# First feed-forward layer of a decoder: rows sorted by expert and computed in 62 float32 pages, in place of all experts for all tokens

**Profile.** One profiled execution on the slowest core, in us unless ns is written; L12 is line 12 of the kernel. 1 busy time (PEld: TensorE's weight loads), 2 busy tenths in 40 slices (PEclk: granted clock), 3 DMA queues, 4 the chain that ended last, 5 costly groups with the idle time before them and its releaser, 6 DMA issues. The chain is left out here.

```text
span 1956.1 us, 47247 instructions
## 1 busy us (share of the span) xinstructions
PE 1868.1 (96%) x14720; PEld 1558.8 (80%) x14720; DVE 1464.1 (75%) x3571; ACT 1256.3 (64%) x2204; POOL 925.3 (47%) x903
## 2 busy tenths in 40 slices
PE   7999999779999999999999799999988999999998
PEld 6888888658888877888878588888876777777776
DVE  3999999867777777777676477777776777777776
ACT  3777777556666666666665477787865665665664
POOL 4444444225555555565555332323223555555555
PEclk9999999879999999999999799999988999999999
DMA  2333343410000001000001133333441011001000
GB/s 81 95 98 98 95 101 93 132 52 17 17 17 17 17 16 33 16 17 17 16 11 57 39 93 97 96 99 94 101 117 43 18 33 34 21 27 32 22 21 22
DMA packets 136848, 103.77 MB, mean 53 GB/s; under 512 B 11041, under 2 KB 127265, under 8 KB 136097
## 3 DMA queue, kind: packets, MB, share of 16 engines
q1 hardware_dynamic: 136736, 102.48, 19.7%
HBM read 52.11 MB, written 16.78 MB: 35 GB/s over the span
## 5 line engine op out<-in xcount | busy, mean ns | idle before, releaser
L1437 POOL TENSOR_TENSOR ff_hl<-probs,ff_hh 128x512 fp32r<-128x512 f32 x320 | 415.6, 1299 | 446.6 <-ACT ff_hh L1127 446.6
L1118 ACT ACTIVATE probs<-bank,bgu 128x512 f32<-128x512 f32 x272 | 187.2, 688 | 180.6 <-PE bank L993 177.6
L1127 ACT CAST ff_hh<-probs 128x512 fp32r<-128x512 f32 x320 | 197.2, 616 | 108.1 <-DVE probs L1331 56.2
L376 PE MATMUL bank<-qk,wd 128*128 128x256 f32 x1024 | 193.2, 312 | 21.3 <-DVE qk L622 8.0
L1437 POOL TENSOR_TENSOR kstage<-probs,kstage 128x512 fp32r<-128x512 f32 x128 | 165.9, 1296 | 66.9 <-ACT kstage L1127 66.7
L991 PE MATMUL bank<-ff_xTh,wg 128*128 128x512 f32 x448 | 188.3, 420 | 0.4
L1013 PE MATMUL bank<-ff_combT,sel 128*128 128x512 f32 x416 | 171.0, 411 | 9.2 <-DVE probs L1331 7.4
L376 PEld LDWEIGHTS bank<-qk,wd 128*128 128x128 f32 x1024 | 142.7, 196 | 44.5 <-issue 18.6
L992 PE MATMUL bank<-ff_xTl,wg 128*128 128x512 f32 x448 | 177.9, 397 | 0.0
L992 PE MATMUL bank<-ff_xTl,wu 128*128 128x512 f32 x448 | 177.8, 397 | 0.0
L991 PE MATMUL bank<-ff_xTh,wu 128*128 128x512 f32 x448 | 177.4, 396 | 0.0
(11 more groups left out here) (160 smaller groups left out, 4612.1 us busy)
## 6 DMA issues: line engine op xcount, KB each, us to landing
kst<-kstage SPq DMA_DIRECT2D x256, 128.0 KB, 2.3
ctx<-in_ctx SPq DMA_DIRECT2D x64, 128.0 KB, 2.2
x<-xnew SPq DMA_DIRECT2D x64, 128.0 KB, 1.9
ff_x<-x SPq DMA_DIRECT2D x32, 256.0 KB, 3.1
ff_xres<-x SPq DMA_DIRECT2D x32, 256.0 KB, 3.3
x<-in_x SPq DMA_DIRECT2D x32, 128.0 KB, 2.3
xres<-in_x SPq DMA_DIRECT2D x32, 128.0 KB, 2.2
x<-ff_xnew SPq DMA_DIRECT2D x16, 256.0 KB, 2.4
```

The costliest lines, as they stand in the source:

```text
L376: last = nc.tensor.matmul(out, mem.stack[:, i, part, 2 * (n % 2) + jj, :], mem.qk[:, part, i * AN:(i + 1) * AN], start=(part == 0), stop=( ...
L1118: nc.scalar.activation(activated[:, n], gate_ps[n], act_fn, bias=mem.bgu[:, 0, b:b + 1])\
L1127: nc.scalar.copy(hh[b % LAG], hid[:, n]).then_inc(h_hi, 1)
L1437: nc.gpsimd.tensor_tensor(hl[b % LAG], hid[:, n], hh[b % LAG].bitcast(F32), ALU.subtract).then_inc(h_lo, 1)
```

**Timings so far.**

- median of three runs: 1954.61 us
- profiled execution, its own time: 1957.94 us
- span in its trace: 1956.1 us
- TensorE matmul busy: 1868.1 us (96%)
- VectorE busy: 1464.1 us (75%)
- ScalarE busy: 1256.3 us (64%)
- GpSimd busy: 925.3 us (47%)
- mean granted TensorE clock: 0.977

**Task.**

```python
x = x + attention_0(layernorm(x), ctx)          # x1
xt = layernorm(x).reshape(-1, 128)              # (8192, 128)
scores = softmax(xt @ gate_w.T)                 # 15 experts
topk_w, topk_idx = top_k(scores, 3)
topk_w = topk_w / (sum(topk_w) + 1e-20)
h = einsum('td,efd->etf', xt, fc1_w) + fc1_b    # each expert: 128 -> 2 x 128
a = gelu(h[..., 128:]) * h[..., :128] * geglu_mult
yexp = einsum('etf,edf->etd', a, fc2_w) + fc2_b
y = sum over the three chosen experts of topk_w * yexp
ys = the same form with the shared weights, 2 blocks of 128, no weight per token
x = x + y + ys                                  # x2
x = x + attention_1(layernorm(x), ctx)          # x3
x = x + ffn_1(layernorm(x))                     # 16 experts, two per token, and a shared part
```

**Change tried.** The first feed-forward layer becomes two passes. The first (`expert_sort`) normalises each group of 512 tokens, computes the shared blocks and the residual to x2, and routes: products with a triangular matrix and with ones give each token its place among those of its expert, and twelve indirect transfers per group scatter the normalised rows to a DRAM tensor with a region per expert. The second (`expert_pages`) runs over 62 pages of 512 rows of one expert: it reads the page's first row and its expert from a table made on the chip, loads rows and weights, and computes gate, up and down in plain float32 (one product each), without the router's weight. In attention 2, six indirect transfers per pair of tiles gather the three results of each token, VectorE adds them to x2 with the router's weights before the layer norm, the sum is stored and loaded again as the residual, and ScalarE normalises in place of GpSimd. The products of the shared blocks are plain float32 too.

```diff
+KTOP = TOPK[0]
+REGION = TOK + FN
+PAGES = (TOK * KTOP + EXPERTS[0] * (FN - 1)) // FN
...
+        def keep_sum(h):
+            at_least(sp, summed, sums_all(h, 1, 1))
+            stand_alone(sp, mem)
+            sp.dma_start(group_of(rt, h), mem.x[:, h.u]).then_inc(kept[h.u], 16)
...
+        def normalise(h):
+            at_least(act, biases_set, sums_all(h, 1, 1))
+
+            at_least(act, tr_done, h.times(1, -1))
+            for t in range(AT):
+                last = nc.scalar.activation(mem.xn[:, h.u, t, :], mem.x[:, h.u, t, :], ACT.Identity,
+                                            bias=mem.ln_bias[:, t:t + 1], scale=mem.rstd[:, t:t + 1])
+            last.then_inc(xn_ready, 1)
...
+        def sum_parts(h):
+            at_least(dve, x_loaded[h.u], h.loads(1))
+            at_least(dve, gathered[h.u], sums(h, 16 * AT * KTOP, 16 * AT * KTOP))
+            for k in range(KTOP):
+                if k:
+                    dve.wait_ge(sum_chain, sums_all(h, KTOP - 1, k))
+                for t in range(AT):
+                    col = t * KTOP + k
+                    last = nc.vector.scalar_tensor_tensor(mem.x[:, h.u, t, :], mem.parts[:, h.u, t, k, :],
+                                                          mem.weight_now[:, h.u, col:col + 1], mem.x[:, h.u, t, :],
+                                                          ALU.mult, ALU.add)
+                last.then_inc(sum_chain if k < KTOP - 1 else summed, 1)
...
+        def gather(h):
+            pool.wait_ge(chosen, sums_all(h, 1, 1))
+            stand_alone(pool, mem)
+            for t in range(AT):
+                for k in range(KTOP):
+                    col = t * KTOP + k
+                    nc.gpsimd.indirect_dma_start(
+                        out=mem.parts[:, h.u, t, k, :], out_offset=None, in_=dram["paged"],
+                        in_offset=bass.IndirectOffsetOnAxis(ap=mem.slot_now[:, h.u, col:col + 1], axis=0))\
+                        .then_inc(gathered[h.u], 16)
...
+def expert_sort(nc, ctx, held, mem, dram, x_dram, out_dram, x_stored):
...
+        def rank(h):
+            pe.wait_ge(marks_ready, h + 1)
+            if h:
+                pe.wait_ge(place, PLACE * (h - 1) + 1)
+            flat = marks[:].rearrange("p t e -> p (t e)")
+            nc.tensor.matmul(rank_ps[:, :], tri[:], flat, start=True, stop=False)
+            for n in range(1, FT + 1):
+                last = nc.tensor.matmul(rank_ps[:, n * NE:], ones[:], flat[:, 0:(FT + 1 - n) * NE],
+                                        start=False, stop=n == FT)
+            last.then_inc(ranks_done, 1)
...
+        def gate_up(g, b):
+            pe.wait_ge(xT_ready, g + 1)
+            if g:
+                pe.wait_ge(act_done, 2 * (g - 1) + b + 1)
+            nc.tensor.matmul(gate_ps[b], wsh[:, b, 0, :], xT[g % 2][:], start=True, stop=True).then_inc(gate_done, 1)
+            if g:
+                pe.wait_ge(hidden, 2 * (g - 1) + b + 1)
+            nc.tensor.matmul(up_ps[b], wsh[:, b, 1, :], xT[g % 2][:], start=True, stop=True).then_inc(up_done, 1)
+
+        def down(g):
+            if g:
+                pe.wait_ge(yT_ready, g)
+            for b in range(2):
+                pe.wait_ge(hidden, 2 * g + b + 1)
+                last = nc.tensor.matmul(y0[:, :], wsh[:, b, 2, :], hid[:, b], start=b == 0, stop=b == 1)
+            last.then_inc(down_done, 1)
+
+        def back_y(g):
+            pe.wait_ge(yT_ready, g + 1)
+            if g:
+                pe.wait_ge(added, g)
+            for t in range(FT):
+                last = nc.tensor.transpose(tail[:, t * P:(t + 1) * P], yT[:, t * P:(t + 1) * P], mem.ident[:])
+            last.then_inc(y_back, 1)
...
+        logits(0)
+        for g in range(FG):
+            more = g + 1 < FG
+            if g == 0:
+                rank(0)
+            if more:
+                transpose_x(g + 1)
+            gate_up(g, 0)
+            gate_up(g, 1)
+            if more:
+                logits(g + 1)
+            down(g)
+            if more:
+                rank(g + 1)
+            back_y(g)
...
+        def route_scores(h):
+            raw = logit_ps[:, :].rearrange("p (t e) -> p t e", t=FT)[:, :, 0:ne]
+            dve.wait_ge(logits_done, h + 1)
+            nc.vector.tensor_reduce(zmax[:], raw, AX.X, ALU.max).then_inc(route, 1)
+            dve.wait_ge(route, ROUTE * h + 1)
+            if h:
+                dve.wait_ge(route_exp, h)
+            nc.vector.tensor_tensor(z[:, :, 0:ne], raw, rows(zmax[:].unsqueeze(2), ne), ALU.subtract).then_inc(route, 1)
+
+        def route_top(h):
+            dve.wait_ge(route_exp, h + 1)
+            for t in range(FT):
+                nc.vector.max(top[:, t, :], pexp[:, t, :])
+            nc.vector.tensor_reduce(psum[:], pexp[:, :, 0:ne], AX.X, ALU.add).then_inc(route, 1)
+            dve.wait_ge(route, ROUTE * h + 3)
+            for t in range(FT):
+                nc.vector.max_index(idx[:, t, :], top[:, t, :], pexp[:, t, :])
+            nc.vector.reciprocal(psum[:], psum[:]).then_inc(route, 1)
+
+        def route_marks(h):
+            which = mem.which[:, h]
+            dve.wait_ge(route, ROUTE * h + 4)
+            nc.vector.tensor_copy(which, idx[:, :, 0:KTOP])
+            nc.vector.tensor_tensor(top[:, :, 0:KTOP], top[:, :, 0:KTOP], rows(psum[:].unsqueeze(2), KTOP), ALU.mult)\
+                .then_inc(route, 1)
+            dve.wait_ge(route, ROUTE * h + 5)
+            for k in range(KTOP):
+                nc.vector.tensor_tensor(onehot[:, :, k, :], mem.iota[:].unsqueeze(1).to_broadcast([P, FT, NE]),
+                                        rows(which[:, :, k:k + 1], NE), ALU.is_equal)
+            nc.vector.tensor_reduce(wsum[:], top[:, :, 0:KTOP], AX.X, ALU.add).then_inc(route, 1)
+            dve.wait_ge(route, ROUTE * h + 6)
+            nc.vector.tensor_tensor(pair[:], onehot[:, :, 0, :], onehot[:, :, 1, :], ALU.add)
+            nc.vector.tensor_scalar(wsum[:], wsum[:], 1e-20, None, ALU.add).then_inc(route, 1)
+            dve.wait_ge(route, ROUTE * h + 7)
+            if h:
+                dve.wait_ge(ranks_done, h)
+            nc.vector.tensor_tensor(marks[:, 0:FT, :], pair[:], onehot[:, :, 2, :], ALU.add).then_inc(marks_ready, 1)
+            nc.vector.reciprocal(wsum[:], wsum[:]).then_inc(route, 1)
+            dve.wait_ge(route, ROUTE * h + 8)
+            nc.vector.tensor_tensor(mem.weight[:, h], top[:, :, 0:KTOP], rows(wsum[:].unsqueeze(2), KTOP), ALU.mult)\
+                .then_inc(route, 1)
+
+        def place_rows(h):
+            here = rank_ps[:, 0:FT * NE].rearrange("p (t e) -> p t e", t=FT)
+            dve.wait_ge(ranks_done, h + 1)
+            if h:
+                dve.wait_ge(place, PLACE * h)
+            nc.vector.tensor_tensor(ranks[:], here, mem.base[:, h % 2, :].unsqueeze(1).to_broadcast([P, FT, NE]), ALU.add)
+            nc.vector.tensor_tensor(mem.base[:, (h + 1) % 2, :], rank_ps[:, FT * NE:], mem.base[:, h % 2, :], ALU.add)\
+                .then_inc(place, 1)
+            dve.wait_ge(place, PLACE * h + 1)
+            for k in range(KTOP):
+                last = nc.vector.tensor_tensor(spots[:, :, k, :], onehot[:, :, k, :], ranks[:], ALU.mult)
+            last.then_inc(place, 1)
+            dve.wait_ge(place, PLACE * h + 2)
+            nc.vector.tensor_reduce(mem.pos[:, h], spots[:], AX.X, ALU.add).then_inc(place, 1)
+            dve.wait_ge(place, PLACE * h + 3)
+            if h >= RING:
+                dve.wait_ge(scattered[h % RING], 16 * FT * KTOP * (h // RING))
+            nc.vector.tensor_copy(posu[:, h % RING, :], mem.pos[:, h].rearrange("p t k -> p (t k)")).then_inc(pos_ready, 1)
...
+        route_scores(0)
+        route_top(0)
+        route_marks(0)
+        place_rows(0)
+        for g in range(FG):
+            more = g + 1 < FG
+            multiply(g, 0)
+            if g + 2 < FG:
+                statistics(g + 2)
+            multiply(g, 1)
+            if more:
+                route_scores(g + 1)
+                route_top(g + 1)
+                route_marks(g + 1)
+            if g + 2 < FG:
+                normalise(g + 2)
+            if more:
+                place_rows(g + 1)
+            add_residual(g)
...
+        for g in range(FG):
+            pool.wait_ge(pos_ready, g + 1)
+            pool.wait_ge(xn_ready, g + 1)
+            for t in range(FT):
+                if t == 1 and g + 2 < FG:
+                    scales(g + 2)
+                for k in range(KTOP):
+                    col = t * KTOP + k
+                    nc.gpsimd.indirect_dma_start(
+                        out=dram["sorted"], in_=xn[:, g % RING, t, :], in_offset=None,
+                        out_offset=bass.IndirectOffsetOnAxis(ap=posu[:, g % RING, col:col + 1], axis=0))\
+                        .then_inc(scattered[g % RING], 16)
...
+def expert_pages(nc, ctx, held, mem, dram, sort_done):
...
+        def load(n):
+            if n >= RING:
+                sp.wait_ge(xT_done, n - RING + 1)
```

(244 more changed lines are left out.)

334 lines of the change are left out of this document (325 added, 9 removed).

**Predicted.** The prediction took TensorE to bound the first feed-forward stage; sort 264, pages 242, seams 35 and attention 2 32 us make 573 in place of 675, plus a little for weight preparation: 1,845 us, range 1,755 to 1,985.

**Effect.** New time over old: 1.067, so slower.

The changed kernel takes 2084.16 us (median of four runs, 2079.82 to 2090.67) against 1953.42 us for the kernel before in the same comparison: 1.067 times as long, with an interval of 1.0645 to 1.0697. That is slower, and outside the range of 1,755 to 1,985 us.

A forecast was written before the change was run, and what follows sets the result against it.

The forecast's parts named there:

- The first feed-forward stage was bound by TensorE, and dropping twelve of fifteen experts saves its time: First feed-forward stage: TensorE busy throughout, sixteen groups about 675 us; twelve of fifteen routed blocks per token go.
- A page costs what TensorE needs, 3.9 us, 242 us for 62 pages: Page pass: three products and eight transposes take about 3.9 us on TensorE, ScalarE and VectorE stay below; 242 us.
- Attention 2 loses 1 us per pair of tiles: Attention 2: six gathers and six scaled additions, normalisation moved to ScalarE, add 1 us to about 10.9 us; 32 us.
- The sort takes 16.5 us per group, 264 us: Sorting pass: VectorE needs 14 to 15 us per group, scatters hide at 0.8 us or need 19 us at twice that.
- It ends slower if an indirect transfer holds GpSimd for some 2 us: Sort then 25 us per group (+136 us), attention 2 about 14 us per pair (+70 us): 2,050 us; slower 0.14.
- The sum: Whole kernel: 264 + 242 + 35 + 32 = 573 us in place of 675, about 102 us less: 1,845 us.
- a little: First feed-forward stage: a small unpriced extra gain from weight preparation that goes, on top of about 102 us.
- The two seams: Drained seams, last scatter and page table, then last page, first gather and sum: 35 us together.
- the 0.95 us estimated from two products of 256 columns: TensorE in the pages: one plain float32 product of 512 columns about 0.95 us, as two of 256 lasted 1.12 us.

**Why the forecast of a gain was wrong.**

The kernel became slower, 2084 us against 1953 us, because two closed loops of waits set the pace of its new stages, and not any engine's work. With the page rows loaded one page earlier it took 1897 us, with the gathers of attention 2 issued around the root instead of behind it 1994 us, and with both 1812 us, which is 7.3% faster than before the change. Neither edit takes work away.

- **The first feed-forward stage was bound by TensorE, and dropping twelve of fifteen experts saves its time: right as to the work.** TensorE's busy time fell from 1868 to 1637 us, and with both loops opened the kernel is 143 us faster than before.
- **A page costs what TensorE needs, 3.9 us, 242 us for 62 pages: this step failed.** The page's work was priced well: TensorE is busy 3.67 us in a page at full clock, and with the rows loaded earlier a page took 3.63 us. But as written a page took 6.72 us, because the load of a page's rows stood behind the store of a finished page in SyncE's program. That store waits for turning back and copy, and the load's rows open the next turn: 2.8 us from its issue to the transposes that need them, and 1.1 us from the store's issue to its own. The forecast compared engines by their busy time and never asked what the load was queued behind. Four buffers looked like three pages of lead; the transposes run two pages ahead and the results return one page late, which uses up all three. (6.72 - 3.9) x 62 is 175 us.
- **Attention 2 loses 1 us per pair of tiles: this step failed too.** A pair went from 10.9 to 14.9 us. The forecast put six gathers on an engine that was 28% busy and six sums on one that was 76% busy, which fits by share. In the order written they follow one another: gathers 7.3 us, landing 2.4 us, sum and statistics 3 us, the root 0.7 us, the choice of the next rows 1.1 us, and then the next gathers. With three gathers ahead of the root a pair took 11.95 us, so the added work itself costs at most 1.0 us per pair, which is what was forecast. (14.9 - 10.9 - 1.0) x 32 is 96 us.
- **The sort takes 16.5 us per group, 264 us: right in size, with some luck.** It took from the first scatter (394.7 us) to the last (654 us) 259 us, 16.2 us per group. Twelve scatters of 0.97 us with 0.30 us between them and a root of 1.04 us are 16.3 us: GpSimd sets it. The forecast had no price for a scatter and took a value between 0.8 us, where VectorE would set the pace with 14 to 15 us, and twice that, where GpSimd would need 19 us; measured were 1.27 us with the gap.
- **It ends slower if an indirect transfer holds GpSimd for some 2 us: the wrong way to the right side.** It holds it for 0.97 us. The kernel was slower for a reason that the forecast hadn't named.
- **The sum.** 1845 us as forecast, plus 175 us for the pages and 96 us for attention 2, is 2116 us; measured were 2084 us. Of the 32 us between, some 23 lie at the start of the stage, where the forecast had credited only "a little" for weight preparation: the first product of its first block starts at 416.9 us in the kernel before, where the splitting of the weights and the spreading of the router's weights come first, and at 393.7 us in the changed one. No run tested this, and the remaining 9 us weren't separated. The two seams were priced well: 5 us from the last scatter to the first page's transposes and 29 us from the last page's to the first normalisation of attention 2, against 35.

The two loops are shown to be closed by changes of a single link. Shortening the page's loop by 0.6 us (no table read before the load) took 26 us off the kernel, and taking one gather of 1.26 us out of a pair, with VectorE's work left as it was, took off 43 us, where 32 pairs x 1.26 us are 40 us; the pair itself fell by 1.19 us. The first was less than 62 x 0.6 = 37 us because the clock fell more often: pages at a granted clock of 1.00 went from 6.5 to 5.9 us, the 0.6 us that the link lost, but 22 pages in place of 17 took over 7 us, nearly all at a clock of 0.6 to 0.8.

TensorE's clock fell as well, but it is the smaller part. In the changed kernel's pages the granted clock is 1.00 or nearly so in most pages and 0.62 to 0.83 in 15 of the 61 turns, and such a page takes 7.4 to 8.3 us in place of 6.5; as the mean is 6.72, the lower clock costs some 0.2 us per page and the loop 2.9 us. In attention 2 the clock was 0.91. With the loops opened it was 1.00 in the pages (rows loaded earlier) and 1.00 in attention 2 (both edits). The Trainium skill (TensorE: Matmul & The Clock Gate, "What's actually happening") knows two levels, 1.2 and 2.4 GHz; means of 0.62 within one page agree with a page partly at the lower one. The same page ("HAM oscillation — how this bites in real kernels") tells of a loop that computes for a short while and waits for a transfer on each turn, and whose clock falls each time; here it fell on some turns only, in this trace on about every fourth.

From the end of the last gather's issue to the sum it is 2.4 us. This is near what the Trainium skill (DMA: Bandwidth & Descriptors, "Anatomy of one DMA — SWDGE (gpsimd) path") states, a fixed cost of about 2 us for such a transfer, most of it completion. Counted from the start of its issue, a gather takes 3.3 us to land (median of 192), of which GpSimd's own 0.96 us are a part.

**What to carry to other kernels.**

When a stage is rewritten, price it twice: by the work of its busiest engine, and by the longest closed loop of waits, followed through the program order of each queue (load behind store, gather behind root). A ring of buffers gives lead only if the load isn't issued behind something that ends late; count the lead from the last thing ahead of it in its queue to its first reader. When no engine is busy and the DMA engines are at a third, change the order before the work.

**What the runs showed of the hardware.**

- An indirect transfer of 128 rows of 512 bytes holds GpSimd for 0.97 us, and the next starts 0.30 us later, gathers and scatters alike; a gather has landed 3.3 us after the start of its issue (median), a scatter 2.2 us.
- A plain float32 product of 512 columns occupies TensorE for 0.86 us at a granted clock of 1.00 (905.97 to 906.83 us in the changed kernel), less than the 0.95 us estimated from two products of 256 columns.
- Reading one table value on SyncE's side and loading from the address that it gives, in place of a fixed one, puts 0.7 us more between the issues of store and load (1.08 against 0.37 us); as the issue itself is 0.1 us shorter (0.33 against 0.43 us), 0.6 us in all.
- With the rows loaded one page earlier the pages' transfers (256 KB of rows in, 256 KB out and 194 KB of weights per page) reached 199 GB/s on one core at a DMA share of 0.71.
